# High and low halves of keys and values made second half first, and the own scores of segment 0 moved to unit 2

**Trace summary.** How to read it: one execution, slowest core, us unless ns; L and a number is a source line. 1 busy time by engine, 2 the same in 40 slices (tenths; PEclk the granted TensorE clock), 3 DMA queues, 4 the chain that set the end, 5 groups by cost and what they waited for, 6 DMA issues and landing times.

```text
span 1211.8 us, 22954 instructions; the slowest of 8 cores (1203.8 to 1211.8 us)
## 1 busy us (share of the span) xinstructions
PE 1045.8 (86%) x7652; PEld 739.8 (61%) x7652; DVE 916.8 (76%) x1801; ACT 761.1 (63%) x2365; POOL 651.9 (54%) x1072
## 2 busy tenths in 40 slices
PE   2866589989998999889988998899899988996798
PEld 1634456656676667666765666667566766664566
DVE  2462288888888888878887887888888777788586
ACT  2331477776777677667766767677777665763233
POOL 1211155666657575766758575665757567465210
PEclk9877699998998999899998999899999897997899
DMA  4000000000000000000000000000000000002000
GB/s 120 18 1 18 9 1 10 2 9 2 9 1 10 6 23 2 9 2 9 2 9 2 28 2 9 2 9 1 10 7 4 1 10 1 10 1 71 1 19 18
DMA packets 8034, 14.53 MB, mean 12 GB/s; under 512 B 1208, under 2 KB 3968, under 8 KB 7792
## 3 DMA queue, kind: packets, MB, share of 16 engines
q1 hardware_dynamic: 7920, 13.08, 3.4%
HBM read 6.80 MB, written 2.10 MB: 7 GB/s over the span
## 4 chain that ended last, share of the span: by engine, by line
PE 42%; DVE 29%; ACT 11%; issue 5%; POOL 2%; DMA 1%; DVEq 0%; ACTq 0%; POOLq 0%
PE ps L1317 7%; PE ps L1283 5%; DVE neg_max L1724 5%; DVE o_tok L1796 5%; ACT e_tok L1103 5%; DVE hot L1733 4%; PE ps L1346 4%; PE ps L1248 3%; DVE lg L1747 3%; DVE prod L1741 3%; PE ps L1286 2%; PE ps L1220 2%; PE ps L1361 2%; PE ps L1439 2%; PE ps L1243 2%
## 5 line engine op out<-in xcount | busy, mean ns | idle before, releaser
L1103 ACT ACTIVATE e_tok<-ps,neg_max 128x128 f32<-128x128 f32 (+1 forms) x384 | 157.1, 423 | 136.8 <-DVE neg_max L1724 135.9
L1317 PE MATMUL ps<-kv_part,hot 128*128 128x256 f32 x1280 | 212.2, 309 | 5.3 <-DVE prod L1741 5.3
L1317 PEld LDWEIGHTS ps<-kv_part,hot 128*128 128x128 f32 x1280 | 175.8, 194 | 25.9 <-issue 17.9
L1733 DVE TENSOR_SCALAR hot<-ps,e_top 128x512 bf16<-128x512 f32 x192 | 137.2, 737 | 40.2 <-ACT e_blk L1040 34.5
L1283 PE MATMUL ps<-k_mean,big_a 32*128 32x256 f32 (+1 forms) x1024 | 157.8, 385 | 6.0 <-ACT e_tok L1103 5.4
L971 POOL TENSOR_TENSOR terms<-v_sel,pt 128x512 f32<-128x512 f32 x126 | 143.2, 1201 | 4.9
L1741 DVE TENSOR_TENSOR prod<-ps,qs 128x512 f32<-128x512 f32 x128 | 87.8, 686 | 76.2 <-ACT v_sel L1160 75.8
L1796 DVE TENSOR_REDUCE o_tok<-terms 128x256 f32<-128x1792 f32 (+1 forms) x64 | 141.5, 2211 | 0.5 <-POOL terms L1502 0.4
L1040 ACT ACTIVATE e_blk<-ps 128x512 f32<-128x512 f32 x192 | 116.3, 631 | 28.9 <-PE ps L1346 27.1
L1346 PE MATMUL ps<-const,e_tok 128*128 128x128 f32 x768 | 121.0, 281 | 1.8 <-ACT pv_t L1040 1.2
L1283 PEld LDWEIGHTS ps<-k_mean,big_a 32*128 32x128 f32 x1024 | 79.9, 190 | 57.5 <-issue 44.8
(11 more groups left out here) (239 smaller groups left out, 2330.0 us busy)
## 6 DMA issues: line engine op xcount, KB each, us to landing
kv_prev<-kv SPq DMA_DIRECT2D x16, 254.0 KB
w<-nsa_w SPq DMA_DIRECT2D x1, 1050.0 KB
w<-nsa_w SPq DMA_DIRECT2D x2, 525.0 KB, 3.7
kv<-x SPq DMA_DIRECT2D x2, 512.0 KB, 6.9
x_store<-v_sel SPq DMA_DIRECT2D x2, 512.0 KB, 2.7
own_prod<-moe_w SPq DMA_DIRECT2D x2, 512.0 KB, 4.9
qs<-x_store SPq DMA_DIRECT2D x2, 512.0 KB, 4.7
out<-kv SPq DMA_DIRECT2D x4, 256.0 KB, 2.1
```

The source lines that it names most:

```text
L1103: nc.scalar.activation(e_tok[:, s % 2, h, 0:n], score(s, h), ACT.Exp, bias=max_of(s)[:, h:h + 1], accum_out=sums[:, t, 0, a * HC + h:a * H ...
L1317: last = nc.tensor.matmul(dst, one, kv_part[:, c, part, a * HC + h, :], start=(c == 0 and part == 0), stop=(c == g and part == PARTS - 1))
L1733: nc.vector.tensor_scalar(hot0[:, c, :], x_bank(("e", u, c)), e_top[:, 0:1], None, ALU.is_ge).then_inc(hot0_ready, 1)
```

**Starting point.**

- median of 3 runs: 1218.21 us (1216.24 to 1225.24)
- profiled execution: 1213.64 us; span of its slowest core 1211.8 us
- PE / DVE / ACT / POOL busy: 86% / 76% / 63% / 54% of the span
- gather, whole (L1312, fp32, two records to each product): 256 records, 71.5 us, mean 393 ns
- gather, split (L1317, fp32r): 1280 records, 212.2 us, mean 309 ns
- high part (L1096, ScalarE): 32 times, median 1052 ns
- low part (L995, VectorE): 32 times, median 1274 ns
- PE busy, 487 to 546 us (first half of the tokens): 49.64 of 59 us
- PE busy, 546 to 612 us (second half): 63.54 of 66 us

**Reference program.**

```python
pc = msoftmax(sc, cmask)                        # scores against block means
sel_scores = jnp.where(not_own, pc, -1.0)
top_idx = jax.lax.top_k(sel_scores, NSEL - 1)[1]   # one block besides the own one
idx = jnp.concatenate([own_idx, top_idx], axis=-1)
sk = jnp.take_along_axis(kb, idx, axis=2)       # keys of the own and the selected block
sv = jnp.take_along_axis(vb, idx, axis=2)
sf = jnp.einsum('bhsd,bhskd->bhsk', q, sk) * scale
of = jnp.einsum('bhsk,bhskd->bhsd', msoftmax(sf, fmask), sv)
```

**Modification.** The halves are made in the other order and one step earlier for half 1: high of half 1 at the end of step 0 and of half 0 in step 1, low of half 1 in step 1 and of half 0 in step 2, behind the own scores. Unit 1 (which uses half 1) is then gathered in two parts. In segment 0 the own scores and the first window maximum go to step 2, as in the other segments, and the moments of two groups go ahead of `block_mean(0)`.

```diff
         def gathered_whole(u):
-            return u % PER < CH
+            return u % PER == 0
...
+        def halves_made(seg, a):
+            return CH * seg + CH - a
         def low_part(eng, engine, seg, a, ready):
-            eng.wait_ge(high_ready, CH * seg + a + 1)
+            eng.wait_ge(high_ready, halves_made(seg, a))
...  ScalarE
-                        if now and q in (1, 2):
-                            high(seg, q - 1)
+                        if now and q == 1:
+                            high(seg, 0)
                         evacuate_all(s, 1)
...
                         evacuate_all(s, 3)
+                        if now and q == 0:
+                            high(seg, 1)
...  TensorE, gather
-                            pe.wait_ge(low_ready, CH * seg + a + 1)
+                            pe.wait_ge(low_ready, CH * (seg + 1) if u % PER >= CH else halves_made(seg, a))
...  VectorE
+                    for k in range(G, GROUPS):
+                        moments(dve, xa, slots_of(k), slots_of(k), R * NORMS.index(("head", k)))
                     block_mean(0)
                     largest(0)
-                    own_scores(0, range(3))
-                    window_max(0, 0)
-                    for k in range(G, GROUPS):
-                        moments(dve, xa, slots_of(k), slots_of(k), R * NORMS.index(("head", k)))
...
-                            if q in (2, 3):
-                                low_part(dve, nc.vector, seg, q - 2, low_ready)
-                            if q == 2 and seg:
+                            if q == 1:
+                                low_part(dve, nc.vector, seg, 1, low_ready)
+                            if q == 2:
                                 own_scores(seg, range(3))
                                 window_max(seg, 0)
+                                low_part(dve, nc.vector, seg, 0, low_ready)
```

**Forecast.** In the first four units of each segment VectorE was taken to set the end, with TensorE waiting for it: 1218 - 9 (start) + 22 (later o_tok) = 1231 us, range 1210 to 1244.

**After the run.** Run time went up by 4.5%.

The change makes the kernel slower: 1276.56 us (1272.88 to 1283.96) against 1221.72 us for the kernel before, a ratio of 1.0452 (95% interval 1.0372 to 1.0533). The profiled execution of the changed kernel has a span of 1271.0 us on its slowest core, against 1211.8 us.

What follows compares the result with a forecast made beforehand.

Steps and rivals of the forecast that it cites:

- moving the own scores of segment 0 gains 9 us: Segment 0: with own scores behind two units, VectorE's first hot starts almost 10 us earlier; gain 9 us, once.
- the moved halves delay o_tok: Other 15 segments, VectorE: o_tok comes 1 to 1.9 us later, taken as 1.45 us, 22 us in all.
- The two causes that were named: Unit 1: rounding of half 1 delays e_blk by 0.7 to 1.0 us; VectorE also makes one low half, 1.22 us.
- the stretch bound by TensorE: Other 15 segments: the TensorE-bound stretch that o_tok releases comes 1 to 1.9 us later, together with o_tok.
- The strongest way to the other side: First four units: TensorE, 86% busy, binds, VectorE absorbs the half in gaps; 1195 us; 0.14 for faster by over 1%.

**Why the prediction was wrong.**

The prediction was 1231 us, slower by 1%; measured were 1276.56 us, a ratio of 1.0452. **The main cause is the clock of TensorE.** In each segment TensorE waits for o_tok, a sum that VectorE makes in the fourth unit. In the odd segments (second half of the tokens) the change lengthened that wait from 1.7 to 3.0 us. Behind it, on the slowest core, the granted clock fell from 1.00 to about 0.55 over 10 us, in which 59 matmul records ran instead of 89; over all eight cores it stood at 1.00 in 5 of 64 odd segments, in 63 of 64 before. With five useless products put into the wait, and nothing else moved, the clock stayed at 1.00 in all 64 and the kernel took 1236.4 us, 40 us less.

- **That moving the own scores of segment 0 gains 9 us** was right. Alone, in the kernel before, it gave a ratio of 0.9917, 10 us.
- **That the moved halves delay o_tok by 1 to 1.9 us a segment, 1.45 us on average, 22 us in all** was too small. Counted from a segment's first hot, o_tok was turned 2.7 us later in odd segments and 1.7 us later in even ones, 30.6 us in 14 segments. The two causes that were named came out nearly as forecast: in segment 7 VectorE waited 1.1 us for the e_blk of unit 1 behind the rounding, and with the low part made in unit 1 the delay was 1.4 us at the start of unit 2. One was missed: the low part that now follows the own scores runs into a GpSimd product and takes 2.7 us instead of 1.4 in odd segments. That with the clock held up only 21.6 us were lost in these segments, close to the 22, is chance: o_tok came 28.1 us later there too, and the stretches behind it were 6.6 us shorter than in the kernel before.
- **That the stretch bound by TensorE, which o_tok releases, only comes later** is the step that failed. It was taken as a fixed length shifted in time. It also got longer, since TensorE entered it after a longer idle time and ran it at a lower clock: from the turning of o_tok to the next segment's first hot it took 532.5 us in 14 segments after the change, 500.3 before, and 493.7 with the wait filled in the odd segments. Of the 62.9 us lost from segment 1 to 15 the filling brought back 41.3. The trace before held the warning: in even segments, behind idle times of 2.4 to 2.7 us, the clock already fell (0.50 to 0.83), and in odd ones, behind 1.7 us, it stood at 1.00 in seven of eight.
- **The strongest way to the other side, TensorE's work as the limit, so that splitting unit 1 would save 14 us,** did not occur: with unit 1 gathered whole again the ratio was 1.0427 (1.0361 to 1.0493), no different from the change. The work saved lies in a stretch where TensorE waits for VectorE anyway. Nor did the lost work bring the clock down.

How the order of two VectorE operations drives this: with the low part put back ahead of the own scores, the changed kernel took 1236.8 us, the wait was 2.1 us, and the clock stayed at 1.00 in 57 of 64 odd segments. The same swap alone in the kernel before cost a ratio of 1.0211, 26 us. It was expected to cost 45 us; the wait grew to 2.7 us there and the clock mostly fell for a shorter time.

ScalarE's order counts nearly as much. With its rounding moved behind the e_blk copies the changed kernel took 1243.0 us, 33 less: on the slowest core 14.8 us because o_tok came earlier, 16.2 us in the stretches behind it. Open is what decides the fall in a single segment. The wait ahead of o_tok stayed at 3.0 us in that kernel, yet the clock behind it was 1.00 in 27 of 64 odd segments, 0.80 to 0.99 in 21 and under 0.70 in 16. TensorE's earlier idle time, 1.1 us in unit 1, was gone there; that it has a part in the fall is likely but was not taken apart.

**What to carry to other kernels.**

When a change delays what a full stretch of TensorE waits for, price the stretch at both clocks: read from the trace whether the clock falls behind idle times as long as the new one would be. Here 1.3 us more of waiting cost another 4.7 us in each odd segment, up to o_tok of the next (459.5 us in the changed kernel less 426.9 with the wait filled, over seven), and two operations of VectorE in the other order decided about 40 us. A saving on an engine that waits in that place was worth nothing that could be measured, and may be left undone. And where an operation is moved on VectorE, look at what GpSimd does at its new place.

**What was not expected of the hardware.**

- More work made the kernel faster: 2.3 us of useless products in the wait of each odd segment won 40 us in all, because the granted clock stayed at 1.00 instead of 0.50 to 0.66. The Trainium skill's page "TensorE: Matmul & The Clock Gate", section "What's actually happening", describes the low clock as the state at rest, which activity lifts; the two levels, 0.50 and 1.00, are seen here in whole stretches.
- The fall is not a fixed answer to one idle time: behind 2.98 us, in segments of the same shape, the clock of the next 10 us was 1.00 in one and 0.50 in another.
- A VectorE difference of two SBUF tensors, 1.2 us when nothing is in its way, took 2.7 us when it began under a GpSimd product with 1.73 us still to run. What it took went by that rest: in segment 7 of four kernels it began with 0.43, 0.82, 1.34 and 1.73 us to run, took 1.39, 1.77, 2.34 and 2.73 us, and each time ended 0.95 to 1.00 us after the GpSimd product. The GpSimd operation behind was held up in turn: in the kernel before a product took 2.11 us instead of 1.11. Where both began within 0.06 us (segment 5 of the kernel before) it was VectorE that kept its 1.22 us, and the GpSimd operation took 1.86 us instead of 0.80.
